# Attention and mixture of experts on one core: operand parts laid out anew in DRAM, their staging tiles moved, a second unit's load moved forward, four probability buffers

## The diff under test

- `q_parts` gets the order unit, token half, part, half of the head, dimension, head, token, and the columns of `wq` are permuted with it, so that a store's outermost index runs over 32 rows (dimension and head) where it ran over 4 heads, and a load's over 16, 32 or 48 rows where it ran over 2, 4 or 6. Every stored row stays 512 bf16; a loaded row becomes two pieces of 4 KB where it was one of 8 KB.
- The repeated loads of K's parts become one DMA for each copy: 10 DMAs in a unit's load in place of 7.
- Q and K need differently ordered tables now: a fourth table, `kcos` (512 KB), is loaded.
- `parts` no longer lies in ring slots: the third and fourth sets go to `a_tok`, `z` and `x1`, which the attention doesn't use. `load_unit(1, 1)` moves from behind the last store and the wait for all stores to behind piece 6's stores.
- A fourth probabilities buffer in the room of `wq_sb`; the waits on `pv_done` change with it. `PLAN_STEPS` is another string plan with the same items.

```diff
@@ -48,10 +48,11 @@
 GROUPS = [3, 2, 1]
 ROWS = sum(GROUPS) * DH
 MROW = ROWS
+NPROB = 4
 SMB = 3
 RING = 3
 GOT = 4
-LOADS = 2 * len(GROUPS) + 1
+LOADS = len(GROUPS) + sum(GROUPS) + 1
 STEPS = [(0, kb) for kb in range(4)] + [(1, kb) for kb in range(8)]
 NSTEP = len(STEPS)
 DIAG = [s for s, (half, kb) in enumerate(STEPS) if kb * P >= half * CH]
@@ -96,8 +97,8 @@
-PLAN_STEPS = [".A..B.W.", "A.B..W...", "AB.W", "A..BW.", "A.B..", "A..B.WW..",
-              "AB...W", "A.B..W..", "AB..W", "A...WB..", "A.B..", "AWW.B"]
+PLAN_STEPS = [".A..B.W.", "A...WB...", "A.BW.", "A.B.W.", "A.B...", "A.B.WW.",
+              "A..B.W.", "AB....W.", "A.B..WW", "A...B", "A..B.", "AWW.B"]
 PLACES = {4: ("mt", 1), 27: ("mt", 0), 37: ("ot", 1), 38: ("ot", 0)}
@@ -213,7 +214,7 @@
     return (NPRO + k) % SMB
-def layer(nc, xT, x, wq, wk, wv, wo, wg, bg, we, be, cos, sin, ksin, out):
+def layer(nc, xT, x, wq, wk, wv, wo, wg, bg, we, be, cos, sin, kcos, ksin, out):
     ctx = ExitStack()
     with ctx:
         def sb(name, shape, dt):
@@ -224,7 +225,7 @@
-        q_parts = nc.dram_tensor("q_parts", [3, 2, UNITS * HALF, 2, G, CH], BF16, kind="Internal").ap()
+        q_parts = nc.dram_tensor("q_parts", [UNITS, 2, 3, 2, HALF, G, CH], BF16, kind="Internal").ap()
         k_parts = nc.dram_tensor("k_parts", [3, UNITS, 2, HALF, S], BF16, kind="Internal").ap()
         routed = nc.dram_tensor("routed", [E * REG, D], F32, kind="Internal").ap()
@@ -242,9 +243,9 @@
         wk_sb = early[:, 2048:2560].rearrange("p (k n) -> p k n", k=KC)
         wv_sb = early[:, 2560:3072].rearrange("p (k n) -> p k n", k=KC)
         cos_sb, sin_sb, ksin_sb = (early[:, 3072 + S * i:3072 + S * (i + 1)] for i in range(3))
+        kcos_sb = early[:, 11264:12288]
         resid = early[:, 6144:8192].rearrange("p (b a t) -> p b a t", b=2, a=2)
-        parts = [room.bitcast(BF16).rearrange("p (k a t) -> p k a t", k=3, a=2) for room in (
-            early[:, 8192:9728], early[:, 9728:11264], arena[:, 2048:3584], arena[:, 4096:5632])]
+        probs_at = [probs[:, 0], probs[:, 1], probs[:, 2], early[:, 0:G * CH].rearrange("p (h t) -> p h t", h=G)]
         x1_all = early[:, 0:NT * D]
         xs = early[:, 8192:9216].rearrange("p (b n) -> p b n", b=2)
         xs_T = early[:, 9216:10240].rearrange("p (b k n) -> p b k n", b=2, k=KC)
@@ -284,6 +285,10 @@
         z = sb("z", [P, 2, D], F32)
         x1 = sb("x1", [P, 2, D], F32)
         x1_out = sb("x1_out", [P, 2, D], F32)
+        parts = [[room.bitcast(BF16).rearrange("p (a t) -> p a t", a=2) for room in rooms] for rooms in (
+            [early[:, 8192 + 512 * k:8704 + 512 * k] for k in range(3)],
+            [early[:, 9728 + 512 * k:10240 + 512 * k] for k in range(3)],
+            [a_tok[:, 0], a_tok[:, 1], z[:, 0]], [x1[:, 0], x1[:, 1], z[:, 1]])]
         stat = sb("stat", [P, 2, 6], F32)
         mv = sb("mv", [P, 2, 2], F32)
         rstd = sb("rstd", [P, 2, 2], F32)
@@ -429,11 +434,12 @@
                     for a in range(2):
                         if u < 2:
-                            dst = q_parts[k, a, b * 64 + u * 32:b * 64 + u * 32 + 32, p].rearrange("r h s -> h r s")
-                            src = parts[par][:, k, a, :]
+                            n = b * HKV + u * 4
+                            dst = q_parts[n:n + 4, p, k, a].rearrange("j d h s -> (d h) j s")
+                            src = parts[par][k][:, a, :]
                         else:
                             dst = k_parts[k, b * HKV:(b + 1) * HKV, a, :, p * CH:(p + 1) * CH]
-                            src = parts[par][a * 64:(a + 1) * 64, k, 0, :]
+                            src = parts[par][k][a * 64:(a + 1) * 64, 0, :]
                         sp.dma_start(dst, src).then_inc(stored[par], 16)
             def load_unit(n, r):
@@ -441,10 +447,11 @@
                 for j, many_q in enumerate(GROUPS):
                     rows = slice(row, row + many_q * DH)
                     row += many_q * DH
-                    src = q_parts[0:many_q, :, bass.ds(n * HALF, HALF)].rearrange("k a d x h s -> (k a) d (x h s)")
-                    sp.dma_start(q_ring[rows, r], src).then_inc(loaded[r], 16)
-                    src = k_parts[j:j + 1, bass.ds(n, 1)].rearrange("k u a d s -> (k u) (a d) s")
-                    sp.dma_start(k_ring[rows, r], src.to_broadcast([many_q, DH, S])).then_inc(loaded[r], 16)
+                    src = q_parts[bass.ds(n, 1), :, 0:many_q].rearrange("u x k a d h s -> (u k a d) x (h s)")
+                    sp.dma_start(q_ring[rows, r].rearrange("p (x t) -> p x t", x=2), src).then_inc(loaded[r], 16)
+                    src = k_parts[j, bass.ds(n, 1)].rearrange("u a d s -> (u a d) s")
+                    for i in range(many_q):
+                        sp.dma_start(k_ring[rows.start + i * DH:rows.start + (i + 1) * DH, r], src).then_inc(loaded[r], 16)
                 sp.dma_start(v_ring[:, r], v_all[:, bass.ds(n * QT * VW, QT * VW)]).then_inc(loaded[r], 16)
             def load_weights(t, src, done):
@@ -453,10 +460,11 @@
             load_weights(wk_sb, wk, wk_loaded)
             load_chunk(0)
-            for t, src in ((cos_sb, cos), (ksin_sb, ksin)):
+            for t, src in ((kcos_sb, kcos), (ksin_sb, ksin)):
                 sp.dma_start(t[:, :], src).then_inc(tables_loaded, 16)
             load_weights(wq_sb[:, :, 0:2 * P], wq[:, 0:2 * P], wq_loaded[0])
-            sp.dma_start(sin_sb, sin).then_inc(tables_loaded, 16)
+            for t, src in ((cos_sb, cos), (sin_sb, sin)):
+                sp.dma_start(t, src).then_inc(tables_loaded, 16)
             load_chunk(1)
             load_weights(wv_sb, wv, wv_loaded)
             load_weights(wq_sb[:, :, 2 * P:D], wq[:, 2 * P:D], wq_loaded[1])
@@ -478,21 +486,23 @@
                 sp.wait_ge(stored[q], stores_of(1))
             sp.wait_ge(v_kept, NCHUNK // 2 + 2)
             load_unit(0, 0)
-            for U in range(4, 9):
+            for U in range(4, 7):
+                store_parts(U)
+            load_unit(1, 1)
+            for U in range(7, 9):
                 store_parts(U)
             max_rows(0, 0, 0, PRO_MT)
             for U in range(9, NPIECE):
                 store_parts(U)
             for p in range(4):
                 sp.wait_ge(stored[p], stores_of(NPIECE // 4))
-            load_unit(1, 1)
             sp.wait_ge(v_kept, NCHUNK + 2)
             def unit(n, r, load):
                 base = NPRO + n * NUSE
                 max_rows(n, r, 1, base + MT_AT[1])
                 if load:
-                    sp.wait_ge(pv_done, n * NSTEP + 3)
+                    sp.wait_ge(pv_done, n * NSTEP + NPROB)
                     load_unit(n + 2, (r + 2) % RING)
                 max_rows(n + 1, (r + 1) % RING, 0, base + MT_AT[0])
@@ -640,7 +650,7 @@
                     pool.wait_ge(exp_done, n * (2 * NSTEP) + 2 * s + 2 + 2)
                     settle()
-                    d = probs[:, s % 3, :, 0:P]
+                    d = probs_at[s % NPROB][:, :, 0:P]
                     pool.affine_select(out=d, in_=d, compare_op=ALU.is_ge, fill=0.0, base=0,
                                        pattern=[[0, G], [1, P]], channel_multiplier=-1).then_inc(masked, 1)
@@ -726,11 +736,11 @@
                 act.wait_ge(rope_sum, U + 1 + 2)
                 if U >= len(parts):
                     act.wait_ge(stored[U % len(parts)], stores_of(U // len(parts)))
-                nc.scalar.activation(parts[U % len(parts)][:, 0, 0:w], roped[:, par, 0:w], ACT.Copy).then_inc(part0, 1)
+                nc.scalar.activation(parts[U % len(parts)][0][:, 0:w], roped[:, par, 0:w], ACT.Copy).then_inc(part0, 1)
                 if U in (3, 9):
                     keep_v(0 if U == 3 else 2)
                 act.wait_ge(res0, U + 1 + 2)
-                nc.scalar.activation(parts[U % len(parts)][:, 1, 0:w], resid[:, par, 0:w], ACT.Copy).then_inc(part1, 1)
+                nc.scalar.activation(parts[U % len(parts)][1][:, 0:w], resid[:, par, 0:w], ACT.Copy).then_inc(part1, 1)
             def keep_out(half, n):
                 nc.scalar.activation(o_sb[:, half], ot[:, :], ACT.Copy).then_inc(o_kept, 1)
@@ -741,7 +751,7 @@
                 for hp in range(2):
                     act.wait_ge(st_ready, n * (2 * NSTEP) + 2 * s + hp + 1)
                     act.wait_ge(pv_done, n * NSTEP + s + 1)
-                    nc.scalar.activation(probs[:, s % 3, 2 * hp:2 * hp + 2, 0:w], st[:, 2 * hp:2 * hp + 2, 0:w],
+                    nc.scalar.activation(probs_at[s % NPROB][:, 2 * hp:2 * hp + 2, 0:w], st[:, 2 * hp:2 * hp + 2, 0:w],
                                          ACT.Exp, scale=SCALE).then_inc(exp_done, 1)
             def gather_attn(t, par):
@@ -757,7 +767,7 @@
                 for s in range(2, NSTEP):
                     weights(n, s)
                     if s == 6:
-                        act.wait_ge(pv_done, n * NSTEP + 4 + 3)
+                        act.wait_ge(pv_done, n * NSTEP + 4 + NPROB)
```

(27 more changed lines are left out.)

## What the kernel has to compute

```python
q, k, v = heads(x @ Wq), heads(x @ Wk), heads(x @ Wv)      # 32, 8 and 8 heads of 16
q, k = rope(q), rope(k)                                     # [x1*cos - x2*sin, x2*cos + x1*sin]
scores = einsum('bkgqd,bkmd->bkgqm', qg, k) / sqrt(16)      # causal, -inf above the diagonal
attn = softmax(scores)
x = layernorm(x + merge(attn @ v) @ Wo)
logits = x @ W_gate + b_gate                                # 8 experts, top 2 of each token
y = relu(x @ W_e[e] + b_e[e])                               # of the two chosen experts, mean of both
x = layernorm(x + y)
```

## Where the time went without the edit

| what | before |
|---|---|
| median of 3 runs (lowest to highest) | 960.25 us (958.06 to 962.0) |
| the profiled execution, its time | 957.67 us |
| its span in the trace | 955.6 us |
| granted PE clock, mean | 0.954 |
| PE busy | 861.0 us (90%) |
| DVE / ACT / POOL busy | 588.4 / 425.9 / 224.3 us |
| PE busy in 190 to 220 us (attention) | 29.81 of 30 us |
| PE busy in 42 to 64 us, its clock | 13.88 of 22 us, 0.88 |
| PE busy in 124 to 148 us, its clock | 4.54 of 24 us, 0.51 |
| DMA engines' mean busy share, 42 to 64 us and 124 to 148 us | 0.27 (91 GB/s), 0.20 (64 GB/s) |
| DMA share in 0 to 28 us | 0.89 (313 GB/s) |

### Its profile

One profiled execution on the slowest core, in us unless ns is written; L12 is line 12 of the kernel. 1 busy time (PEld: TensorE's weight loads), 2 busy tenths in 40 slices (PEclk: granted clock), 3 DMA queues, 4 the chain that ended last, 5 costly groups with the idle time before them and its releaser, 6 DMA issues.

```text
span 955.6 us, 18130 instructions
## 1 busy us (share of the span) xinstructions
PE 861.0 (90%) x4825; PEld 394.2 (41%) x4858; DVE 588.4 (62%) x1244; ACT 425.9 (45%) x632; POOL 224.3 (23%) x406
## 2 busy tenths in 40 slices
PE   7969719999999999999999999899991999999696
PEld 3635403444344444444433443255551444444232
DVE  4549817888888888888888886057774111111166
ACT  1312215666666666666666665644330233333110
POOL 4314201222122221222212222124442000000363
PEclk9979959999999999999999999999995999999899
DMA  9322221100111001111011100066754344444377
GB/s 340 110 88 78 80 82 48 42 26 32 48 48 43 24 28 48 48 44 30 22 47 48 46 2 14 12 211 211 256 200 176 110 134 139 142 134 132 111 227 233
DMA packets 48393, 93.01 MB, mean 97 GB/s; under 512 B 6768, under 2 KB 18544, under 8 KB 46832
## 3 DMA queue, kind: packets, MB, share of 16 engines
q1 hardware_dynamic: 37056, 64.65, 21.1%
q0 software_dynamic: 5120, 16.78, 5.5%
q10 hardware_dynamic: 6192, 11.27, 3.1%
HBM read 57.43 MB, written 32.77 MB: 94 GB/s over the span
## 4 chain that ended last, share of the span: by engine, by line
PE 76%; DVE 7%; DMA 7%; issue 5%; ACT 2%; SPq 2%; POOL 1%; DVEq 0%; POOLq 0%; ACTq 0%
PE ot L1216 15%; PE st L1200 14%; PE sm L1340 14%; PE sm L1177 14%; PE st L1149 3%; PE st L1276 3%; PE sm L1175 3%; DMA v_ring<-arena 2%; PE st L1332 2%; PE sm L1188 2%; DMA attn<-experts_out,gpos 1%; DMA q_parts<-arena 1%; PE sm L1295 1%; DVE stat L976 1%; PE st L1359 1%
## 5 line engine op out<-in xcount | busy, mean ns | idle before, releaser
L744 ACT ACTIVATE arena<-st 128x1024 f32<-128x1024 f32 (+3 forms) x384 | 292.4, 811 | 190.7 <-PE st L1200 160.8
L919 DVE TENSOR_REDUCE pmax<-sm 128x1 f32<-128x512 f32 (+3 forms) x432 | 267.2, 665 | 64.1 <-PE sm L1177 62.8
L1177 PE MATMUL sm<-k_ring,arena 96*128 96x512 bf16 (+3 forms) x768 | 199.7, 330 | 29.1 <-DMA v_ring<-arena 27.3
L1200 PE MATMUL st<-arena,k_ring 99*128 99x512 bf16 (+3 forms) x768 | 185.7, 331 | 9.2 <-ACT arena L744 6.1
L1216 PE MATMUL ot<-arena,v_ring 128*32 128x512 f32 (+3 forms) x1536 | 158.9, 501 | 1.9 <-ACT o_sb L736 1.7
L644 POOL TENSOR_SCALAR_AFFINE_SELECT arena<-arena 128x512 f32<-128x512 f32 x128 | 80.9, 638 | 304.2 <-ACT arena L744 304.1
L1340 PE MATMUL sm<-arena,early 128*128 x312 | 141.7, 598 | 0.3 <-issue 0.3
L917 DVE TENSOR_REDUCE nmax<-sm 128x1 f32<-128x384 f32 (+3 forms) x176 | 103.1, 636 | 38.0 <-PE sm L1177 34.8
L1088 DVE TENSOR_TENSOR early<-sm,attn 128x512 f32<-128x512 f32 x39 | 26.9, 691 | 134.6 <-PE sm L1340 134.6
L1200 PEld LDWEIGHTS st<-arena,k_ring 99*128 99x128 bf16 x768 | 60.9, 98 | 104.4 <-ACT arena L744 63.1
L1177 PEld LDWEIGHTS sm<-k_ring,arena 96*128 96x128 bf16 x768 | 72.0, 99 | 57.6 <-DVE pmax L919 14.1
(11 more groups left out here) (141 smaller groups left out, 716.5 us busy)
## 6 DMA issues: line engine op xcount, KB each, us to landing
early<-routed SPq DMA_DIRECT2D x39, 256.0 KB, 2.8
experts_out<-early ACTq DMA_DIRECT2D x39, 256.0 KB, 2.8
arena<-we SPq DMA_DIRECT2D x8, 1024.0 KB, 7.0
arena<-q_parts SPq DMA_DIRECT2D x16, 384.0 KB
attn<-xT SPq DMA_DIRECT2D x4, 1024.0 KB, 11.0
arena<-q_parts SPq DMA_DIRECT2D x16, 256.0 KB
x_res<-x SPq DMA_DIRECT2D x16, 256.0 KB, 3.0
out<-attn SPq DMA_DIRECT2D x16, 256.0 KB, 4.0
```

What stands on the lines that cost most here:

```text
L744: nc.scalar.activation(probs[:, s % 3, 2 * hp:2 * hp + 2, 0:w], st[:, 2 * hp:2 * hp + 2, 0:w], ACT.Exp, scale=SCALE).then_inc(exp_done, 1)
L919: return nc.vector.tensor_reduce(dst, src, AX.X, ALU.max)
L1177: ins = nc.tensor.matmul(sm[:, par, col:col + w], q_ring[0:ROWS, r, q_col(h, qt * P):q_col(h, qt * P) + P], k_ring[0:ROWS, r, k0:k0 + w], ...
L1200: ins = nc.tensor.matmul(st[:, h, 0:CH - c0], k_ring[0:MROW + 3, r, kb * P:(kb + 1) * P], q_ring[0:MROW + 3, r, q_col(h, half * CH) + c0:q ...
```

## On the chip

New time over old: 0.9616, so faster.

The kernel after takes 923.34 us in the median of four runs (920.55 to 924.91), the kernel before 959.74 us (958.06 to 962.0): ratio 0.9616, 95% interval 0.9584 to 0.9648, 36.4 us less.

A forecast was written before the change was run, and what follows sets the result against it. PE was taken to set the time nearly everywhere, standing long only in two head waits, 27.3 us. Terms 19 + 8 - 1 + 7.5 = 33.5 us took 960.25 to about 927 us, range 914 to 940 us.

The forecast's parts named there:

- The second wait goes because unit 1's load moves forward: net 19 us.: Head, before unit 0: PE's 19.2 us wait for unit 1's load goes once it is issued earlier; net 19 us gained.
- The 1.5 us that the prediction set aside for SP's and ACT's remaining work: Head, at the second wait: 1.5 us given back for remaining SP and ACT work, offset by 1.5 us of clock.
- The first wait shrinks by 6.5 us, and 1.5 us of clock come back: 8 us.: Head, 8.1 us wait: store 3 us less, load 5 less, issues 1.5 more; with 1.5 of clock, 8 us gained.
- the three additional DMAs, put at 1.5 us: Head, first wait: three more DMA issues in a unit's load cost 1.5 us.
- The extra table costs 1 us.: Head: loading the fourth table, 512 KB at 313 GB/s, takes 1.7 us, part of it hidden; cost about 1 us.
- Four buffers and a more even plan: 0.5 us a unit, 7.5 us.: Loop: ACT's waits for weighings and scores' weight-load waits for ACT partly go; 0.5 us for each of 15 units, 7.5 us.
- The other side: Loop: new plan makes PE wait 2.5 us more a unit for ACT or DVE, 37 us; 971 us; slower 0.02.

## Review

### Why the prediction was right in its time, and where its reasons missed

Measured is 923.34 us, 36.4 us less than before; foretold were 927 us, 914 to 940 us.

**The main cause.** PE no longer stands 27.3 us for two loads (8.1 and 19.2 us). Over both places together the larger part of that is the layout's: with the old layout, transfers and tables put back alone the kernel took 940.15 us, 16.8 us more, and with the load of unit 1 put back behind the last store alone 930.56 us, 7.2 us more; with both put back it took 952.19 us, 28.9 us more. With the old order of dimensions the DMA engines were 0.29 busy in the mean during the first load, and with the new one 0.93.

**"The second wait goes because unit 1's load moves forward: net 19 us."** The size was right: between one group of the last projections and one of unit 0's weighings, points that both chains of waits pass, 17.7 us went. Giving it to the move alone was the step that failed. With the load late but the wide layout (the new order, with 16 to 48 rows in a transfer's outermost index), PE waited 10.0 us, not 19.2 us, as the last store landed in 2.1 us and the load some 4 us after its last issue. With the load early but the old layout, PE still met a new wait of 3.6 us: SP waits for the last stores to land (6.6 us, 1.5 us in the wide layout) before it sends unit 0's row maxima, and the load, narrow again and issued among the stores, had held them up. The last two were issued at nearly the same time with the load early and late, and had landed after about 9.2 and 5.5 us. So in the old layout the move brought 12.0 us of the kernel's time, 13.5 us between the two points, not 19 us; in the new layout it brought 7.2 us, 9.7 us between the points, and the layout the rest. The 1.5 us that the prediction set aside for SP's and ACT's remaining work fit the change as a whole and are too little for the move alone.

**"The first wait shrinks by 6.5 us, and 1.5 us of clock come back: 8 us."** The mechanism was right, the size a little low: the wait went altogether, 9.3 us up to a group of V's projection behind it, and 10.6 us if counted from PE's first group of 16 matmuls, which leaves out by how much xT landed later in one trace. The store came in 5.0 us sooner (2.1 for 7.1 us), the last DMA of the load 6 us sooner (4.3 for 10.25 us), and the three additional DMAs, put at 1.5 us, cost nothing: ten took 4.7 us to issue, the seven before 4.9 us. That the outermost index does it is shown for the loads: with a hole in DRAM that keeps it at 6, 4 and 2 for Q, the same pieces and K's copies as before, which alone cost nothing, the load took 14.1 us in all, PE waited 3.2 us and the kernel took 928.04 us. By the Trainium skill's page "DMA: Bandwidth & Descriptors" (section "Why a DMA increments its semaphore by 16 and not by 1") the number of engines used is the largest, up to 16, that divides the slowest dimension of both sides; by that rule it is 16 in place of 6, 4 and 2, and the share of 0.93 against 0.38 agrees in direction. For the stores the gain in landing is measured, but no run slowed them alone.

**"The extra table costs 1 us."** Not seen, though no run takes the table out alone. PE's first group of 16 matmuls started at 12.6 us before and at 13.8 us after, but between 12.2 and 13.8 us in six kernels that all have the table, and at 13.8 and 14.3 us in two without it.

**"Four buffers and a more even plan: 0.5 us a unit, 7.5 us."** The size was right: the period fell from 29.68 to 29.19 us, 7.3 us in 15 units. The prediction didn't part the two, and named two waits as the source, ACT's for weighings and those of the scores' weight loads for ACT. With the old plan and four buffers the period was 29.47 us (927.13 us in all); with three buffers and the new plan 29.26 us (924.36 us, not told apart from the kernel after by time). So the plan carries 0.28 us of the 0.49 us a unit with four buffers and 0.42 us with three; the fourth buffer carries 0.21 us under the old plan and at most 0.07 us under the new. ACT's waits for weighings (25.6 us before) are not the source under the new plan: they came back with three buffers, 24.5 us, and cost nearly nothing, with ACT busy two thirds of the loop. The waits of the scores' weight loads for ACT go the same way as the time (45.4 us before, 4.5 us after, 36.8 us with the old plan and 9.7 us with three buffers, these two over a stretch 15 us shorter), but not in proportion to it, and lie mostly under running matmuls (PE was busy 29.8 of 30 us in 190 to 220 us before, and 29.6 us after). Which wait of PE's the loop's gain comes from stays open.

**The other side**, a plan that makes PE wait longer, didn't come about; the waits of the maxima's weight loads for DVE did grow from 11.4 to 26.4 us, but PE's own matmuls hardly waited for DVE (0.2 us in 160 to 560 us).

The terms erred in opposite ways (9.3 us up to the first point for 8 less 1, 17.7 for 19, 7.3 for 7.5) and make 34.3 us where 33.5 us were forecast. That the total fits so well is partly luck, since the second wait went by another division between move and layout than forecast. The profiled executions show only 32.8 us of gain, as that of the kernel after is the slowest of its four and that of the kernel before, 957.67 us, is below all four of its times.

### What to carry to other kernels

Where a load is waited for and the DMA engines are a third busy, look at the outermost index of each transfer on both of its sides as well as at its place: here the order of dimensions was worth more than the earlier issue in all, though at the second wait the earlier issue was worth more (9.7 to 13.5 us against 5.8 to 9.6 us). A load moved in among stores can hold these up, and a wait for all stores in one queue delays whatever is issued behind it, so follow the queue past the load that you move. And a long total of waits on an engine off the critical path (ACT's 25 us) need not be a gain in store: under the new plan, removing it was worth 0.07 us a unit at most.

### What the runs showed of the hardware

- An issue's hold on SP's queue depends on how the transfer is cut: 0.37 us in the median where the outermost index runs over 16 to 48 rows, 0.71 us for a smaller transfer and 0.74 us for the same size where it runs over 2 to 6. Ten such DMAs held the queue about as long as seven before.
- Behind short waits for ACT and DVE at the head's end, 4.3 and 2.3 us, the granted clock was at the lower level, 0.50, from 108 to 120 us, though PE was busy 3.80 of 4 us from 116 to 120 us, and eight matmuls took 1.86 us in place of 0.99 us. Removing the 19.2 us wait shortened this stretch (118 to 144 us before) but did not remove it.
- The first transfer of xT landed between 5.2 and 6.6 us after its issue in nine profiled executions of nine kernels, and PE's first group of 16 matmuls started between 12.2 and 14.3 us: single traces can't be compared below that without a common point. From that group on, five traces agreed to 0.01 us over the next 62.7 us.
- 128 KB stores with an outermost index of 4 landed in about 7 us, with one of 32 in 2.1 us. Stores of the first kind, issued in a row, held the share of the DMA engines at 0.27 (94 to 96 GB/s) from 110 to 126 us of the kernel before.
